# A decoder layer on eight cores: Wo, Wr, Wkf and Wvf multiplied in whole fp32, shifts turned on TensorE, two layernorm steps on ScalarE, and new orders

## The chip, the cores and the metric

The kernel runs on the 8 cores of one Trainium2 chip. The batch of 32 elements is divided, four per core, and every core runs the same program on its own four elements, with no exchange between cores. The metric is the device time of one execution in microseconds (us), which is that of the slowest core. Engines are named as in the profile: PE (TensorE matmul), PEld (TensorE weight load), DVE (VectorE), ACT (ScalarE), POOL (GpSimd), SP (SyncE, which issues most DMAs).

## What is computed

Per element, x has 256 tokens of 256 channels. Three blocks follow each other, each with a residual and a layernorm (without scale or shift):

```python
q, k, v = heads(x @ Wq.T + bq), heads(x @ Wk.T + bk), heads(x @ Wv.T + bv)        # 16 heads of 16
s = (q @ Wq_lsr) @ (k @ Wk_lsr).T / sqrt(32)                                      # per head, low rank 32
y = softmax(causal(s)) @ v
x = layernorm(x + y @ Wo.T + bo)                                                  # attention
a = softmax((x @ wq.T) @ (ctx @ wk.T).T / sqrt(32)); a = where(mask == 0, 0, a)   # 120 context tokens
x = layernorm(x + swapped(a @ (ctx @ wv.T)) @ proj.T + proj_b)                    # cross attention
xr, xk = mu_r * x + (1 - mu_r) * previous(x), mu_k * x + (1 - mu_k) * previous(x)
x = layernorm(x + sigmoid(xr @ Wr.T) * (relu(xk @ Wk.T) ** 2 @ Wv.T))             # FFN; its Wk, Wv are Wkf, Wvf below
```

## The kernel before, in words

**Steps and orders.** The work of an element n is a list of named steps: `q`, `k`, `v` (projections), `S` and `T` (scores), `PV`, `z` (Wo), `xt` (transpose of x1), `kx`, `vx`, `sc`, `g`, `zz` (cross attention), `xx` (transpose of x2), `kf`, `rf`, `vf` (FFN). Each engine runs its own list in strict order, written by hand in the tables `SP_ORDER`, `PE_ORDER`, `ACT_ORDER`, `DVE_ORDER` and `POOL_ORDER`: `S2.3` is step S of element 2, part 3. The lists interleave the elements, so that element 1's scores run beside element 0's FFN. A step waits on semaphores for its inputs and for the buffer that it overwrites; behind a waiting step its whole engine waits. `lsr`, `fold`, `bias`, `wx`, `c`, `pb` are steps done once, which fold weights and biases. `warm` steps are matmuls on a tile of zeros (`idle`), whose result nobody reads.

**Products in parts.** fp32r matmuls take one record each, but keep fewer bits. So for `q`, `k`, `v`, `z`, `kf`, `rf`, `vf` weight and activation are each split into a high part (cast to fp32r) and a low part (the rest), and three products are added: high x high, high x low, low x high. Of the activations ACT makes the high part (`xhi`, `yhi`, `xkhi`, `xrhi`, `sq`) and POOL or DVE the low one (`xlo`, `ylo`, `xklo`, `xrlo`, `klow`); DVE splits the weights once (`weight`, lines 889 and 892). A product is 12 matmuls of 256 columns (lines 480 and 489). The products of the cross attention are whole fp32 already, where the trace shows two records per matmul.

**Scores.** q and k in parts go to `parts`, from where `spread` (line 341, six DMAs for each of q and k, 12 per element) lays them out in `stack`, 48 rows for each pair of heads, with rows of constants (edges) below. `S` computes a chunk of scores into one of two wide PSUM tiles (`ps_wide`, 4 or 8 heads per chunk, six chunks per element, of these two narrow ones with 8 matmuls of 128 columns and four wide ones with 4 of 256); DVE takes the row maxima (`max`, line 957). When the three chunks of a half (8 heads) are done, `neg` negates them and splits them in two parts, and turns them in blocks of 32 (line 976). They are then written to DRAM (`maxima`, line 350) and read back (`shift`, line 359) as two more rows of `stack`. `T` computes the same scores turned, with the shift already subtracted (53 rows instead of 51), ACT takes their exponential (`exp`, line 725), and `PV` multiplies with v. `stack` has three slots (`RING`).

**PSUM.** All other products use two banks, `ps_m0` and `ps_m1`, in turn in the order of PE's list: a step may start once the step two before it has been read. A `warm` step takes a bank too.

**Layernorm.** DVE computes sum, statistics and variance + eps; POOL raises to the power -0.5 (`dev`, line 1140); DVE normalises (`norm`, line 1043), for all three norms of the element.

## Time and profile before

| | |
|---|---|
| three runs | 168.72, 170.09 (median), 175.65 us |
| profiled execution, its own time | 171.4 us |
| its span on the slowest core (7) | 169.2 us |
| spans of the eight cores | 164.2 to 169.2 us, mean granted clock 0.941 to 0.972 |
| busy on core 7 | PE 139.9 (83%), PEld 112.2, DVE 119.7 (71%), ACT 64.5 (38%), POOL 40.4 us |
| DMA | 14.00 MB, mean 83 GB/s |

The span is from the first to the last instruction of a core; the time of the execution has about 2 us more around it. Busy shares are averages over a filling phase, a dense middle and a long thin end, so they say little until they are read by stretch. The chain of waits follows back from the last instruction what released each step. PE records are pipelined: the length of one overlaps the next, and the distance between two starts is what a matmul costs in a row of them.

### The profile page before, as it was taken

To read this page: it belongs to the slowest core of one execution; us is meant where nothing else is said; L and a number is where in the kernel's file an instruction comes from. 1 tells how busy PE (TensorE), PEld (TensorE's weight loads), DVE (VectorE), ACT (ScalarE), POOL (GpSimd) and SP (SyncE) were. 2 spreads that over 40 slices of the span, in tenths; PEclk is the share of its full clock that TensorE was granted. 3 is DMA by queue.
4 is the path that set the end of the run, shared out by engine and by line. 5 is a ranking of instruction groups with operands and counts; after the bars stand their busy time and mean duration, and the time that the engine had idled before them with its cause. 6 is when DMAs were issued, how large, how long until landed. Compare 5 with 4: busy or idle time off the path is not lost.

```text
span 169.2 us, 3564 instructions; the slowest of 8 cores (164.2 to 169.2 us)
## 1 busy us (share of the span) xinstructions
PE 139.9 (83%) x1300; PEld 112.2 (66%) x1300; DVE 119.7 (71%) x279; ACT 64.5 (38%) x121; POOL 40.4 (24%) x51
## 2 busy tenths in 40 slices
PE   0469299999299999999799999999978967889930
PEld 0459288678268675886567878697847956767830
DVE  3143921789347596777789978879998877788752
ACT  3101330201262560527524577754756116602500
POOL 0083323000110400301051215340181712511001
PEclk9999858999956995999999999999999999999996
DMA  4893467667967401064600030000100100110101
GB/s 79 210 269 88 143 187 187 99 167 201 248 155 205 90 10 31 10 188 122 166 12 0 4 99 1 8 4 14 52 2 20 46 2 0 33 35 0 62 0 62
DMA packets 12970, 14.00 MB, mean 83 GB/s; under 512 B 3770, under 2 KB 9786, under 8 KB 12923
## 3 DMA queue, kind: packets, MB, share of 16 engines
q1 hardware_dynamic: 12761, 13.28, 29.5%
q0 software_dynamic: 192, 0.49, 1.8%
q8 instruction: 10, 0.16, 0.5%
q14 instruction: 7, 0.06, 0.1%
HBM read 6.30 MB, written 1.18 MB: 44 GB/s over the span
## 4 chain that ended last, share of the span: by engine, by line
PE 35%; issue 22%; DVE 16%; DMA 10%; POOL 9%; ACT 4%; SPq 2%; POOLq 1%; DVEq 0%; ACTq 0%
PE ps_m L480 8%; PE ps_m L489 6%; PE ps_wide L523 5%; DVE row_max L957 5%; DMA stack<-shift_dram 4%; PE ps_o L570 2%; DMA yu<-in_lsr 2%; DMA stack<-parts 2%; POOL rstd L1140 2%; PE ps_wide L536 2%; PE ps_m L441 2%; PE ps_m L603 2%; DMA shift_dram<-shift_turned 2%; ACT p L725 2%; POOL yT_lo L822 2%
## 5 line engine op out<-in xcount | busy, mean ns | idle before, releaser
L957 DVE TENSOR_REDUCE row_max<-ps_wide 128x4 f32<-128x1024 f32 (+1 forms) x24 | 28.7, 1211 | 4.6 <-PE ps_wide L536 4.4
L523 PE MATMUL ps_wide<-stack 53*128 53x256 f32 (+3 forms) x256 | 27.6, 315 | 4.8 <-DMA stack<-shift_dram 3.1
L725 ACT ACTIVATE p<-ps_wide 128x1024 f32<-128x1024 f32 x24 | 24.3, 1026 | 15.6 <-PE ps_wide L536 15.5
L523 PEld LDWEIGHTS ps_wide<-stack 53*128 53x128 f32 (+1 forms) x256 | 18.6, 191 | 12.5 <-issue 7.0
L1140 POOL TENSOR_TENSOR rstd<-var,neg_half 128x2 f32<-128x2 f32 x12 | 9.2, 765 | 38.2 <-DVE var L1012 38.0
L816 POOL TENSOR_TENSOR xT_lo<-x_in,xT_hi 128x512 fp32r<-128x512 f32 x4 | 5.3, 1314 | 35.2 <-ACT xT_hi L680 35.2
L570 PE MATMUL ps_o<-p,v_pad 128*32 128x256 f32 (+1 forms) x256 | 13.2, 352 | 0.0
L666 PE MATMUL ps_m<-idle 128*128 128x256 bf16 x80 | 10.3, 273 | 2.3 <-DVE sum L1019 1.1
L822 POOL TENSOR_TENSOR yT_lo<-y32T,yT_hi 128x512 fp32r<-128x512 f32 x4 | 5.2, 1301 | 25.0 <-ACT yT_hi L731 25.0
L935 DVE SCALAR_TENSOR_TENSOR parts<-ps_m,bq_fold,parts 128x256 fp32r<-128x256 f32 x8 | 3.5, 473 | 10.5 <-ACT parts L688 10.5
L570 PEld LDWEIGHTS ps_o<-p,v_pad 128*32 128x32 f32 x256 | 7.8, 117 | 4.1 <-issue 0.9
L666 PEld LDWEIGHTS ps_m<-idle 128*128 128x128 bf16 x80 | 7.2, 98 | 4.3 <-DVE sum L1019 1.3
L480 PE MATMUL ps_m<-xT_hi,hi_Wq 128*128 128x256 f32 x16 | 6.1, 379 | 4.7 <-POOL xT_lo L816 3.1
L1003 DVE BATCH_NORM_STATS2 bn<-sum 128x6 f32<-128x256 f32 x24 | 9.0, 417 | 0.3
L828 POOL TENSOR_TENSOR x_res<-x_res,c 128x512 f32<-128x512 f32 x4 | 5.1, 1278 | 16.0 <-DMA x_res<-in_x 16.0
L688 ACT ACTIVATE parts<-ps_m,cols 128x256 fp32r<-128x256 f32 x8 | 3.4, 471 | 14.4 <-DMA stack<-parts 8.4
L688 ACT ACTIVATE parts<-ps_m,bq_fold 128x256 fp32r<-128x256 f32 x8 | 3.4, 471 | 13.1 <-PE ps_m L480 13.1
L1043 DVE TENSOR_SCALAR sum<-sum,mv,rstd 128x256 f32<-128x256 f32 x16 | 5.9, 408 | 3.0 <-POOL rstd L1140 3.0
L935 DVE SCALAR_TENSOR_TENSOR parts<-ps_m,cols,parts 128x256 fp32r<-128x256 f32 x8 | 3.5, 478 | 5.8 <-ACT parts L688 5.8
L480 PEld LDWEIGHTS ps_m<-xT_hi,hi_Wq 128*128 128x128 f32 x16 | 4.1, 254 | 5.4 <-issue 3.3
L775 ACT COPY x2T<-ps_m 128x512 f32<-128x512 f32 x4 | 2.3, 587 | 13.6 <-PE ps_m L468 13.6
L986 DVE STREAM_TRANSPOSE yu<-ps_o 128x512 f32<-128x512 f32 x8 | 5.7, 708 | 1.4 <-PE ps_o L570 1.4
(152 smaller groups left out, 369.6 us busy)
## 6 DMA issues: line engine op xcount, KB each, us to landing
stack<-parts SPq DMA_DIRECT2D x48, 128.0 KB, 3.0
x_in<-in_x_turned SPq DMA_DIRECT2D x4, 256.0 KB, 6.7
p<-in_weights SPq DMA_DIRECT2D x2, 512.0 KB, 8.3
x_res<-in_x SPq DMA_DIRECT2D x4, 256.0 KB, 3.1
out_x<-sum SPq DMA_DIRECT2D x8, 128.0 KB, 1.8
p<-in_weights SPq DMA_DIRECT2D x1, 768.0 KB, 9.5
p<-in_weights SPq DMA_DIRECT2D x2, 256.0 KB, 3.6
w_whole<-in_weights SPq DMA_DIRECT2D x1, 512.0 KB, 5.8
```

The lines of the kernel that those rows point to most:

```text
L480: last = nc.tensor.matmul(bank[:, a * T:(a + 1) * T], ww, ss, start=(e == 0), stop=(e == len(terms) - 1))
L489: last = nc.tensor.matmul(bank[:, j * C:(j + 1) * C], ss, ww, start=(e == 0), stop=(e == len(terms) - 1))
L523: nc.tensor.matmul(target[:, at_h:at_h + width], stack[slot_of(n)][r0:r0 + rows_n, left, h // 2, rows_at:rows_at + P], stack[slot_of(n)][r ...
L570: last = nc.tensor.matmul(ps_o[VW * j:VW * (j + 1), half, at_g + T - width:at_g + T], v_pad[slot_of(n)][:, tile, h, :], p[:, c, at_h:at_h ...
L666: nc.tensor.matmul(bank[:, 0:2 * P], idle[:, 0:P], idle[:], start=True, stop=True)
L688: last = nc.scalar.activation(parts[s][:, 0, a, :], bank[:, a * T:(a + 1) * T], ACT.Identity, bias=bias[a])
L725: nc.scalar.activation(p[:, c, :], wide_of("T", n, c)[:], ACT.Exp).then_inc(exp_done[c], 1)
L822: ops.tensor_tensor(yT[1][:], y32T[:], yT[0][:].bitcast(F32), ALU.subtract).then_inc(g_["yT_lo"], 1)
L935: last = nc.vector.scalar_tensor_tensor(parts[s][:, 1, a, :], bank[:, a * T:(a + 1) * T], bias[a], parts[s][:, 0, a, :].bitcast(F32), op0= ...
L957: nc.vector.tensor_reduce(row_max[:, half, :, j0:j0 + nj, tile], wide_of("S", n, c)[:].rearrange("p (g j w) -> p g j w", j=nj, g=2), AX_X, ...
L1003: last = nc.vector.bn_stats(bn[i][:, j, :], src[:, j, :])
L1140: nc.gpsimd.tensor_tensor(rstd[i][:], var[i][:], neg_half[:], ALU.pow).then_inc(rstd_done[i], 1)
```

## The change

- **Products.** Wo, Wr, Wkf and Wvf stay whole in `w_whole`; `z`, `kf`, `rf` and `vf` are 4 matmuls of 256 columns in fp32 (`rows_out`, `tokens_out`) on whole activations. The steps `yhi`, `ylo`, `xkhi`, `xklo`, `xrhi`, `xrlo`, `klow` and four `weight` steps go; Wvf is halved in place (`wvf`). The square of relu is taken by ACT alone (`ksq`). `c` has two products instead of four.
- **Shifts.** `neg` no longer turns in blocks; PE turns the 128x32 tile (`turn`, into a ps_m bank), DVE copies it out (`turnc`), and SP issues four DMAs from SBUF to `stack`. The way over DRAM goes.
- **First element.** q0 and k0 are written in two halves to `ps_o` and `ps_wide1` instead of the ps_m banks, split and spread half by half, in 24 DMAs instead of 12. The channels are laid out so that a half holds 8 heads.
- **Layernorm.** The first and second norm of every element are applied by ACT (`norm` in `ACT_ORDER`), for which POOL computes minus mean and its product with rstd; the third (`fin`) stays on DVE.
- **Context.** One buffer per element for ctxT, kxT and vx, without waits for reuse.
- **Orders.** All five tables are new, as is the order of the weight loads. There are 144 `warm` matmuls instead of 80, 28 of them before `q1`, 40 behind `vf3`.

```diff
-    warm15.4 warm12.4 xx3 warm13.4 warm1.4 warm5.4 warm8.4 warm9.4 warm16.4 warm18.4 warm0.4 kf3 rf3 warm2.4 vf3
+    xx3 warm26.8 warm24.8 warm7.4 kf3 rf3 vf3 warm27.8 warm1.4 warm6.4 warm19.4 warm11.4 warm0.4 warm13.4 warm9.4
+    warm10.4
...
-        SPLIT = ("Wq", "Wk", "Wv", "Wo", "Wr", "Wkf", "Wvf")
+        SPLIT = ("Wq", "Wk", "Wv")
...
-        w_whole = sb("w_whole", [P, 2, KC, C])
+        w_whole = sb("w_whole", [P, 6, KC, C])
+        wT = {name: w_whole[:, i] for i, name in enumerate(("Wo", "Wxv", "Wp", "Wr", "Wkf", "Wvf"))}
...
+        def half_of(what, n, a):
+            if n == 0:
+                return ps_o[:, a, 0:T] if what == "q" else ps_wide[1][:, 512 * a:512 * a + T]
+            return bank_of(what, n)[:, a * T:(a + 1) * T]
...
-            def load_shift(n, half):
-                sp.wait_ge(shift_saved[slot_of(n)][half], dma_count(n, 1))
+            def load_shift(n, half):
+
                 sp.wait_ge(v_["shift_turned"], 2 * n + half + 1)
...
+                    for i in range(NT):
+                        r0, s0 = 64 * g + ONES_ROW, 16 * g + 8 * i
+                        sp.dma_start(stack[slot_of(n)][r0:r0 + 2, 0, half::2, i * P:(i + 1) * P].bitcast(F32),
+                                     shift_turned[s0:s0 + 8, half, :]) \
+                            .then_inc(shift_loaded[slot_of(n)][half], 16)
...
+            def turn(n, half):
+
+                bank = bank_free("turn", n, half)
+                pe.wait_ge(v_["shift_lo"], 2 * n + half + 1)
+                nc.tensor.transpose(bank[0:BLOCK, 0:P], shift_parts[:, half].rearrange("p e w j -> p (e w j)").bitcast(F32), ident) \
+                    .then_inc(filled["f_turn"], 1)
...
+            def tokens_out(bank, src, w):
+
+                for j in range(NT):
+                    for k in range(KC):
+                        last = nc.tensor.matmul(bank[:, j * C:(j + 1) * C], src[:, k, j * P:(j + 1) * P], wT[w][:, k, :],
+                                                start=(k == 0), stop=(k == KC - 1))
                 return last
...
+            def normalised(n, i, tiles):
...
+                act.wait_ge(neg_mr_done[i], shifted_before(n, i) + 1)
...
+                    last = nc.scalar.activation(dst[:, j, :], src[:, j, :], ACT.Identity, bias=neg_mr[i][:, j:j + 1],
+                                                scale=rstd[i][:, j:j + 1])
...
+            def turnc(n, half):
+                dve.wait_ge(filled["f_turn"], 2 * n + half + 1)
                 if n:
+                    dve.wait_ge(shift_loaded[slot_of(n - 1)][half], dma_count(n - 1, 4))
+                nc.vector.tensor_copy(shift_turned[:, half, :], bank_of("turn", n, half)[0:BLOCK, 0:P]) \
                     .then_inc(v_["shift_turned"], 1)
...
+                if shifted(n, i):
+                    nc.gpsimd.tensor_scalar(neg_mean[i][:], mv[i][:, :, 0], -1.0, None, ALU.mult) \
+                        .then_inc(neg_mean_done[i], 1)
+                    pool.wait_ge(rstd_done[i], n + 1)
+                    pool.wait_ge(neg_mean_done[i], shifted_before(n, i) + 1)
+                    nc.gpsimd.tensor_tensor(neg_mr[i][:], neg_mean[i][:], rstd[i][:], ALU.mult).then_inc(neg_mr_done[i], 1)
```

SP's queue from the load of x of element 2 on, before. The first 24 spreads are those of elements 0 and 1:

```order
L331 DMA x_in<-in_x_turned 128x2x256
L341 DMA stack<-parts 16x4x512 x24
L350 DMA shift_dram<-shift_turned 4x32x32
L324 DMA w_whole<-in_weights 128x4x256
L369 DMA ctxT<-in_ctx_turned 128x2x120
L331 DMA x_in<-in_x_turned 128x2x256
L359 DMA stack<-shift_dram 2x1024 x2
L310 DMA p<-in_weights 128x6x256
L350 DMA shift_dram<-shift_turned 4x32x32
L341 DMA stack<-parts 16x4x512 x6
```

The same place now:

```order
L356 DMA x_in<-in_x_turned 128x2x256
L370 DMA stack<-parts 16x4x256 x24
L391 DMA ctxT<-in_ctx_turned 128x2x120
L373 DMA stack<-parts 16x4x512 x12
L382 DMA stack<-shift_turned 2x4x128 x4
L391 DMA ctxT<-in_ctx_turned 128x2x120
L356 DMA x_in<-in_x_turned 128x2x256
L388 DMA x_res<-in_x 128x2x256
L373 DMA stack<-parts 16x4x512 x6
L382 DMA stack<-shift_turned 2x4x128 x4
L373 DMA stack<-parts 16x4x512 x6
L348 DMA w_whole<-in_weights 128x4x256
```

The first 24 spreads are of element 0 alone, half as wide, and 12 of element 1 follow; only then come the four shift DMAs. The write to `shift_dram` is gone, and x of element 3 and the weights stand behind the shifts instead of ahead of them.

ACT's list for the last element, from the transposed x2 on, before (`r_tanh` is reused as xk, `dx` as xr):

```order
L775 COPY x2T<-ps_m 128x2x256
L781 CAST xk_hi<-r_tanh 128x512
L786 CAST xr_hi<-dx 128x512
L791 ACTIVATE k_relu<-ps_m 128x512
L796 ACTIVATE k_act_hi<-k_relu 128x512
L803 ACTIVATE r_tanh<-ps_m 128x512
```

Now, with the step ahead of it:

```order
L835 ACTIVATE r_tanh<-ps_m 128x512
L845 ACTIVATE x<-sum,neg_mr,rstd 128x256 x2
L823 COPY x2T<-ps_m 128x2x256
L829 ACTIVATE k_relu<-ps_m 128x512
L859 ACTIVATE k_act<-k_relu 128x512
L835 ACTIVATE r_tanh<-ps_m 128x512
```

The casts of xk and xr are gone; the norm of x2 has moved in, and the square writes the whole activation.

PE's list now, from kf of element 2 to its end (`square` is the identity, `x` is x2, `dx` is xr, `idle` are the fillers):

```order
L514 MATMUL ps_m<-xk,w_whole 128x256 x4
L677 MATMUL ps_m<-w_whole,a_nrm 120x256 x2
L522 MATMUL ps_m<-w_whole,dx 128x256 x4
L686 MATMUL ps_m<-g_sb,vx 128x256 x2
L522 MATMUL ps_m<-w_whole,k_act 128x256 x4
L721 MATMUL ps_m<-idle 128x256 x24
L496 MATMUL ps_m<-square,x 128x128 x4
L721 MATMUL ps_m<-idle 128x256 x20
L514 MATMUL ps_m<-xk,w_whole 128x256 x4
L522 MATMUL ps_m<-w_whole,dx 128x256 x4
L522 MATMUL ps_m<-w_whole,k_act 128x256 x4
L721 MATMUL ps_m<-idle 128x256 x40
```

Each product is four matmuls. Before, the order there was kf2, rf2, g3, zz3, vf2, 20 fillers, xx3, 32 fillers, kf3, rf3, 4 fillers, vf3. So rf2 has moved between g3 (row 2) and zz3 (row 4), xx3 has 24 fillers ahead of it, and behind the last product stand 40.

## Rows read from the trace of the kernel before

**Rows 1.** windows; busy us of each engine and its instructions, granted clock, DMA share, GB/s.

```profile
29.20:45.90 16.70, 13.21 (x123) 10.13 (x123) 12.25 (x20) 2.89 (x8) 0.00 (x0) 1.00 0.74 178
45.90:53.30 7.40, 7.25 (x44) 5.83 (x44) 4.56 (x9) 3.54 (x7) 1.27 (x1) 0.56 0.70 171
...
100.00:124.40 24.40, 24.16 (x305) 19.09 (x301) 21.07 (x59) 16.18 (x28) 8.39 (x8) 1.00 0.09 25
```

**Rows 2.** the chain of waits, first 60 us; start us, us, what.

```profile
1.75 3.97 DMA yu<-in_lsr
...
26.41 1.43 PE ps_m L489 x12
...
31.17 2.21 DVE row_max L957 x2
...
36.30 3.00 DMA shift_dram<-shift_turned
...
39.62 6.15 DMA stack<-shift_dram
```

**Rows 3.** source line L341, the spreads' DMAs: durations min/median/max in ns, landing in us.

```profile
L341 SPq DMA_DIRECT2D stack<-parts x48: 547/583/1212, 17.0 to 80.5; - x48
...
DMA to landing us min/median/max: 2.7/3.0/8.3
```

**Rows 4.** timeline of POOL, 10 to 15 us; start us, us, instruction.

```profile
10.54 0.19 POOL L1122 MEMSET ones_row<- 1x128 f32 x1
...
14.37 0.29 POOL L1132 CAST identb<-square 128x128 bf16<-128x128 f32 x1
```

**Rows 5.** timeline of PE, 31 to 124 us; start us, us, instruction.

```profile
31.68 0.59 PE L454 MATMUL ps_m<-hi_Wo,yu 128*128 128x256 f32 x2
32.11 0.59 PE L454 MATMUL ps_m<-lo_Wo,yu 128*128 128x256 f32 x2
...
64.79 2.68 PE L570 MATMUL ps_o<-p,v_pad 128*32 128x256 f32 x32
...
72.16 0.39 PE L489 MATMUL ps_m<-hi_Wo,yT_hi 128*128 128x256 f32 x1
...
73.79 0.66 PE L523 MATMUL ps_wide<-stack 53*128 53x128 f32 x8
...
74.62 0.51 PE L523 MATMUL ps_wide<-stack 51*128 51x256 f32 x4
...
75.23 1.15 PE L593 MATMUL ps_m<-ctxT,wx_fold 128*128 128x120 f32 x8
...
122.96 1.51 PE L570 MATMUL ps_o<-p,v_pad 128*32 128x256 f32 x32
```

**Rows 6.** groups by line; busy us, mean ns of one | idle before.

```profile
L1140 POOL TENSOR_TENSOR rstd<-var,neg_half 128x2 f32<-128x2 f32 x12 | 9.2, 765 | 38.2 <-DVE var L1012 38.0
...
L1043 DVE TENSOR_SCALAR sum<-sum,mv,rstd 128x256 f32<-128x256 f32 x16 | 5.9, 408 | 3.0 <-POOL rstd L1140 3.0
...
L688 ACT ACTIVATE parts<-ps_m,bq_fold 128x256 fp32r<-128x256 f32 x8 | 3.4, 471 | 13.1 <-PE ps_m L480 13.1
...
L731 ACT CAST yT_hi<-y32T 128x512 fp32r<-128x512 f32 x4 | 2.5, 616 | 6.7 <-DVE y32T L997 6.7
```

**Rows 7.** timeline of PE from 126 us on; start us, us, instruction [idle before].

```profile
126.71 0.36 PE L480 MATMUL ps_m<-xk_hi,hi_Wkf 128*128 128x256 f32 x1 [1.18 <-DVE xk_lo L842]
...
139.70 0.60 PE L468 MATMUL ps_m<-square,sum 128*128 128x128 f32 x4
...
152.62 0.60 PE L468 MATMUL ps_m<-square,x 128*128 128x128 f32 x4
...
153.90 3.23 PE L666 MATMUL ps_m<-idle 128*128 128x256 bf16 x28 [0.24 <-ACT x2T L775]
157.05 0.38 PE L480 MATMUL ps_m<-xk_hi,hi_Wkf 128*128 128x256 f32 x1
...
160.92 0.36 PE L489 MATMUL ps_m<-hi_Wvf,k_act_hi 128*128 128x256 f32 x1 [0.37 <-DVE k_act_lo L1084]
```

442 lines of the change are left out of this document (222 added, 220 removed).

## The prediction, made before the changed kernel had run

> **What bounds the kernel now.** I read the windows first, then the first 46 us of the chain of waits, then PE's timeline, because each stretch has another limit. Until 45.9 us the kernel fills its pipeline: in 29.2 to 45.9 PE is busy for 13.2 of 16.7 us and DVE for 12.3 [rows 1], and the chain runs through DVE's first row maxima, a write of the shifts to DRAM (3.00 us) and their way back into the stack (6.15 us) [rows 2]. From 45.9 to 124.4 PE is the bound: its busy time fills the windows (24.16 of 24.40 us, DVE 21.07, ACT 16.18) [rows 1]. From 124.4 on the work is one long chain of small steps per batch element; PE then also carries fillers (matmuls on `idle`, 28 in 3.23 us [rows 7]).
>
> So I cut the 169.2 us span of core 7 into four: 45.9 to the first T chunk, 78.5 to the end of the last PV (124.4), 10.75 to the end of z3 (135.15), 34.05 to the end. The profiled execution took 171.4 us; the median of the three runs is 170.09, 1.3 below.
>
> **Stretch 1, the filling.** The low-rank factors land at 5.72 [rows 2]; they are now issued before Wq instead of behind it, so about 0.8 earlier (between 0 and 2, the queue of 256 KB that stood ahead). Sixteen fillers run from about 1.3 us, and q0 starts at about 10.4. The low parts of q0's first half are ready about 12.6 (two 0.47 us steps [rows 6], with DVE's copy of the bias ahead). The spread of element 0 is now 24 DMAs instead of 12, at 0.58 plus 0.03 us each on SP's queue [rows 3]. The first score chunk needs the first 18: 12.6 + 18 x 0.615 = 23.7, plus a landing of 2.9 is 26.6. But PE is later: c0 stands right behind k0 and waits for the constants, which POOL needs 4.1 us for (10.54 to 14.66) [rows 4] and which now stand behind xT_lo of element 1 (done about 14.4): 18.5. Behind that PE has c0, 8 fillers, q1, wx0 and k1, some 9.4 us partly at the lower clock: first S chunk at 27.9 (before 29.2).
> DVE then does two maxima of 1.2 (half of 2.21 [rows 2]) to 30.95; klo1 must wait until the k half of the old spread has left `parts` (24 x 0.615 + 2.9 = 30.3), then ACT 0.84 and DVE 0.88: 32.1. One more maximum and the two `neg` steps: 33.7. PE turns, DVE copies behind one more maximum: 35.2. On SP the six DMAs of spread1.1, released at 32.1, run to 35.8; the four shift DMAs, which replace the write to and the read from DRAM, take 2.4 and land 2.9 later: T0 at 41.2. The shifts no longer queue behind x3 and the whole weights, which move behind them. **Stretch 1: 41.2, minus 4.7.** Best 38.5 (spreads cost nothing), worst 45.5 (below).
>
> **Stretch 2, PE's work.** A split product is 12 matmuls, and z takes 73.79 - 72.16 = 1.63 us with its filling [rows 5]. The fp32 product of c with Wo shows what a whole one costs: the pairs start 32.11 - 31.68 = 0.43 apart [rows 5], so four matmuls of 256 columns are 1.72 against 1.43 for 12 split ones back to back [rows 2], 0.119 each: **plus 0.29 per product**, 16 of them. At the lower of the clock's two levels, 1.2 instead of 2.4 GHz (45.9 to 53.3 was granted 0.56 [rows 1]), it would be twice that.
> The Trainium skill's page "FP8 and Floating Point Precision", TensorE Precision Notes, has a true fp32 product as 4 passes: by that, an estimate, 4 x 4 x 0.119 = 1.90, plus 0.48 each; with the 14 that lie on the path the time would be 2.6 us above mine. The 0.43 of the row is 3.6 passes, and I take the row.
> Between T0 and PV3.1 the order now holds six products (+1.74); one more wide and one more narrow chunk, since two S chunks moved behind T0 (0.61 and 0.83 [rows 5], +1.44); vx3 (+1.0); v2 moved ahead of T0 (-1.6); seven turns. No row shows a turn; the nearest is the transpose of x, four of 128x128 in 0.60 [rows 7], so between 0.14 and 0.28; I take 0.25, +1.75. Together +4.3. Against it: T0 now follows PE work without the 3 us gap, after which PE ran at 0.56 until 53.3 (about 2.5 us lost), and the second slow piece (one PV 2.68 against 1.51 [rows 5], with its neighbour 1.5 lost) has no wait before it that the change removes; I let it stand at 1.0. Waits for a DMA or DVE were 1.4 and stay at 0.5. **Stretch 2: 78.5 + 4.3 - 2.5 - 0.5 - 0.9 = 78.9.** DVE, at 86% there, loses the two layernorm steps (16 of 0.41 us [rows 6]), xk_lo, k_act_lo and three weight splits, so it can't take over. ACT loses three casts per element (0.62 [rows 6]) and gains four norm passes of 0.47.
>
> **Stretch 3.** Before: vx3, kf1, g2, zz2, rf1, vf1, z3, with PE idle 1.18 ahead of kf1 for xk_lo [rows 7]. Now without vx3 (-1.0), with four whole products (+1.16), no xk_lo (-1.2) and rf1 between g2 and zz2, which covers a wait of 0.6 (I count 0.1): **9.6, minus 1.15.** z3 no longer needs yhi (0.62 [rows 6]) and ylo; they were hidden, since z3 stands behind vf1 on PE.
>
> **Stretch 4, the chain of element 3.** sum1 no longer waits for x3 of element 1 on DVE (-0.65). Norm 0: POOL adds neg_mean and neg_mr behind rstd (0.77 [rows 6]). No row shows them; a POOL memset of two columns bounds them below at 0.10 [rows 4], rstd above at 0.77; I take 0.17 each, near the memset, since they are plain multiplications; the ACT pair is 0.84 against DVE's 0.73 [rows 6]: +0.45. rf2 moved between g3 and zz3: +0.15 net. xx3 waits for gate2 (the bank of vf2) and then for 20 fillers of 0.12: zz3 + 5.4 instead of zz3 + 4.43 [rows 7]: +0.95, in which the second norm is hidden. From xx3 to kf3 4.43 us pass now [rows 7]; xk_hi, xk_lo and mixr ahead of it go: -1.5. kf3 to vf3, 3.87 [rows 7], becomes 1.85 + 1.72: -0.3, because rf3 now covers relu and the square. vf3 itself +0.29. The 40 fillers behind vf3 end about 1 us before the last store. **Together -0.6: 33.4.**
> The Trainium skill's page "ScalarE: Activation LUTs", What ACT_TABLE_LOAD costs, adds 93 ns for each per-partition operand, and a norm on ACT has two where the 0.47 us row has one: by that, as an estimate, the one norm on the path costs 0.1 to 0.2 more than my sum has.
>
> **Sum:** 41.2 + 78.9 + 9.6 + 33.4 = 163.1 against 169.2, minus 6.1. The profiled execution would be 165.3; the median 170.09 - 6.1 = **164.0**. Its own range, from 2.5 either way in stretch 1, 2 in stretch 2 and 1.5 in the rest, is 160 to 168.
>
> **Rivals.**
> *The filling gains nothing.* The doubled spreads crowd SP's queue and the DMA engines. The longest landing of such a piece was 8.3 us [rows 3]; with that for the k half the first S chunk is near 32 and T0 near 45.5: 167.4, a median of 168.3, no change. For it speaks the DMA share 0.74 of 29.2 to 45.9 [rows 1]; against it that the pieces are half as large. Chance 0.18.
> *The turn holds PE (slower).* A turn stands in PE's strict order, waits for DVE's last maximum and both neg steps, and holds one of only two ps_m banks until DVE's copy. Before, this wait was on SP. DVE is at 86% in the dense stretch and a maximum takes 1.2 us, so a turn may cost 1.6 us each: 8 x 1.6 = 12.8, a median of 176.8. It decides from (6.1 + 3.4) / 8 = 1.2 us per turn. Against it: in the order each turn stands two or more steps behind the last S chunk of its half. Chance 0.12.
> *A larger gain.* T0 at 38.5 and no slow piece left: 159.4 for the median. For it: once primed, PE has no gap of over 1 us before stretch 4. Chance 0.12.
> That the products don't turn into four whole fp32 ones is excluded by the order, which shows x4 on `w_whole`.
>
> **The numbers.** The forecast has 0.58, and the rest is above. This measurement can tell about 2% from no change, so faster means below 166.7. Of the forecast 0.55 lies below it, with 0.12 of the larger gain: 0.67. Within 2%: 0.18 + 0.03 = 0.21. Slower: 0.12. The range 159 to 170 holds the forecast, the hidden gain and part of the larger one, and leaves out mainly the slow turn.
>
> **What would show it.** Stretch 1 is right if T0 (first matmuls that read `stack` with 53 rows) starts near 41 and the first maximum near 28.5; it is wrong if SP still issues spreads then. The product is right if eight records of w_whole start 0.215 apart. The turn is right if PE's idle time ahead of it and of its bank's next user is under 0.3 each; over 1.2 the slower rival has it. The clock is right if the granted share is 1.00 from T0 to 60 us. Stretch 4 is right if xx3 starts 5.4 after zz3 and kf3 3.0 after that. What would break the whole: another wait in stretch 2, where I have let a strictly ordered PE run with 0.5 us of waits in all.

## The result, and the profile after

The changed kernel takes **180.69 us** in the median (179.91 to 183.41), the kernel before 169.41 in the same comparison: a ratio of **1.065, with an interval of 1.052 to 1.078**. I had forecast 164.0. The profiled execution took 180.4 us with a span of 178.5 on its slowest core, against 171.4 and 169.2 before; all eight cores are slower. In some executions the cores of one die, or of both, show a lower granted clock and take longer; below, a second figure called "clean" is the median of the other executions, and of the three rows of the table with a star, profiled in such an execution, only what shows on both dies is used.

The spans and granted clocks of four of the cores after the change:

```profile
core: us from the first to the last instruction, mean granted TensorE clock
core 0: 178.5 us, clock 0.924
core 1: 173.7 us, clock 0.951
core 3: 173.8 us, clock 0.941
core 7: 174.6 us, clock 0.941
```

Four lines of the page after the change (busy time; the span in 40 slices of 4.46 us), and two of the page before (slices of 4.23 us):

```profile
PE 157.1 (88%) x1304; PEld 120.9 (68%) x1304; DVE 102.5 (57%) x243; ACT 65.5 (37%) x125; POOL 35.4 (20%) x60
PE   7973597599999909999889999999999996899995
PEclk9999759755999975699999999999999999999999
DMA  4872464733282760026403400010000300010101
```
```profile
PE   0469299999299999999799999999978967889930
PEclk9999858999956995999999999999999999999996
```

PE is busier than before (157.1 us against 139.9), DVE and POOL are less busy, and ACT is about as busy, as meant. What catches the eye is the single 0 in PE's row (near 64 us), where before there was work, and three stretches at the lower clock.

Cut where the prediction cut, on the slowest core of each kernel (us): to the first T chunk 45.9 before and 49.7 after (forecast 41.2); to the end of PV3.1 78.5 and 86.2 (forecast 78.9); to the end of z3 10.75 and 9.0 (forecast 9.6); to the end 34.05 and 33.6 (forecast 33.4). The slowest core was 7 before and is 0 now. **The last two stretches came out as forecast to 0.6; the first missed by 8.5 and the second by 7.3.**

Since the slowest core changes from execution to execution, I also took the mean over the eight cores of the profiled execution, with PE's idle time and its loss to the clock (busy time x (1 - granted clock), summed over windows of 1 us). This is the table that the experiments are read by; each row is one profiled execution, and the length less idle time and clock loss is PE's work:

| mean of 8 cores, us | to first S chunk | from there to first T chunk | T0 to PV3.1: length (idle, clock loss) | rest | median of all executions (clean) |
|---|---|---|---|---|---|
| before | 28.7 | 15.2 | 77.8 (2.7, 2.9) | 44.7 | 169.4 (169.4) |
| changed | 32.0 | 13.3 | 87.8 (7.7, 4.8) | 42.6 | 180.7 (180.4) |
| whole weights early | 32.1 | 13.8 | 86.5 (5.3, 5.7) | 42.6 | 180.3 (180.3) |
| constants first | 33.0 | 14.2 | 88.8 (6.9, 6.7) | 42.6 | 182.5 (182.5) |
| POOL's order as before * | 28.0 | 19.3 | 88.7 (6.1, 7.7) | 42.7 | 184.0 (179.6) |
| spreads of element 0 whole | 31.0 | 13.1 | 89.0 (6.2, 7.7) | 42.7 | 181.2 (181.1) |
| whole spreads, whole weights early | 32.5 | 14.3 | 85.9 (6.0, 4.4) | 42.7 | 181.0 (180.9) |
| edge rows first, whole weights early * | 31.5 | 14.8 | 86.2 (3.7, 7.3) | 42.5 | 181.6 (180.2) |
| v2 behind T0, whole weights early | 32.1 | 12.6 | 86.8 (3.2, 6.9) | 42.6 | 180.4 (179.8) |
| 24 fillers between chunks, whole weights early * | 32.7 | 14.5 | 85.6 (3.9, 3.2) | 42.6 | 179.9 (179.9) |
| all transfers moved | 25.5 | 19.2 | 89.2 (3.1, 11.7) | 42.7 | 181.5 (181.3) |
| **edge rows near 9 us, whole spreads, whole weights early** | 31.7 | 14.7 | 82.5 (4.0, 2.9) | 42.6 | **175.9** (175.6) |

The kernel before, measured again beside these, had medians of 170.6 to 171.8.

So on the mean core the change costs 9.3 us (166.4 to 175.7): plus 10.0 between T0 and PV3.1, of which 3.1 is work, 5.0 idle time and 1.9 clock; plus 1.4 ahead of T0 (3.3 to the first S chunk, less 1.9 from there to T0); minus 2.1 in the tail.

**Where PE waits after the change.** PE's timeline of core 0, the three pieces with the longest idle time (in brackets), and two pieces of POOL's:

```profile
19.70 1.56 PE L476 MATMUL ps_m<-w_whole,yu 128*128 128x256 f32 x4 [4.07 <-issue]
33.38 0.50 PE L569 MATMUL ps_wide<-stack 51*128 51x256 f32 x4 [1.86 <-DMA stack<-parts]
66.92 2.03 PE L658 MATMUL ps_m<-w_whole,ctxT 128*120 128x256 f32 x4 [4.19 <-issue]
```

```profile
19.17 0.29 POOL L1178 CAST identb<-square 128x128 bf16<-128x128 f32 x1
19.64 2.32 POOL L1155 DMA_DIRECT2D stack<-in_edges  x4 [0.18 <-issue]
```

The first is c0, which waits for POOL's constants (the last of them ends at 19.46). The second is the first score chunk. The third is vx0. "Issue" means that the profile shows no releaser; the code has vx0 wait for the whole Wxv and Wp, and SP's queue shows when they were asked for:

```profile
55.44 4.43 SPq L373 DMA_DIRECT2D stack<-parts  x6
59.91 0.59 SPq L348 DMA_DIRECT2D w_whole<-in_weights  x1
```

They stand behind the k half of element 2's spread, and landed 6.9 us after the issue, when PE had been idle for 4.2 us. On the eight cores this wait is 4.2 to 6.1 us. Part of the 6.9 us may be another transfer's: POOL had issued two DMAs of edge rows at 57.8 and 58.4 us, and in a later run, where the last edge rows lay 13 us back (core 1, all transfers moved), the same 512 KB landed in 4.0 us. No turn appears among the waits of any core.

The clock, in windows of core 0 (start and end, length, busy us of PE, PEld, DVE, ACT, POOL, granted clock, DMA share, GB/s):

```profile
34.00:44.00 10.00, 10.00 (x61) 8.15 (x57) 6.22 (x9) 2.13 (x6) 0.00 (x0) 0.50 0.41 134
45.00:60.00 15.00, 14.70 (x174) 11.26 (x174) 9.94 (x15) 6.41 (x12) 3.37 (x4) 1.00 0.49 146
65.00:75.00 10.00, 8.08 (x65) 4.91 (x65) 4.46 (x9) 3.04 (x5) 0.00 (x0) 0.51 0.04 13
```

From T0 to vx0 no core loses anything to the clock; all of the 4.8 us between T0 and PV3.1 lie behind the wait for the whole weights. The low piece (a stretch at the lower of the clock's two levels) at 34 to 44 us lies ahead of T0, on this core alone at that length, and PE had no idle time in it.

**The first score chunk** waits for a spread that was issued at 23.8 us and landed 9.5 us later. The landings of element 0's spreads on core 0, of those issued up to 18 us, and of those near 22 to 24.5:

```profile
DMA to landing us min/median/max: 2.0/2.1/2.2
...
DMA to landing us min/median/max: 3.0/4.1/9.5
```

Between the two groups POOL issued four DMAs of edge rows (19.64 above). The chunk needs two of these as well, and the last of them landed at 32.2 us (29.6 to 32.2 on the eight cores), 1.2 ahead of the chunk.

### The profile page after: what moved, and what is told of

It is laid out like the page before. It is cut to its first block, busy times and chain, and to the rows that moved or that the text cites. A ratio compares the mean times of both kernels' runs of the same rounds, so it can differ in the third digit from the quotient of the medians.

```text
span 178.5 us, 3559 instructions; the slowest of 8 cores (173.7 to 178.5 us)
## 1 busy us (share of the span) xinstructions
PE 157.1 (88%) x1304; PEld 120.9 (68%) x1304; DVE 102.5 (57%) x243; ACT 65.5 (37%) x125; POOL 35.4 (20%) x60
## 4 chain that ended last, share of the span: by engine, by line
PE 59%; SPq 14%; DVE 8%; DMA 7%; issue 7%; ACT 2%; POOL 1%; DVEq 0%; POOLq 0%; ACTq 0%
PE ps_wide L569 10%; PE ps_m L522 9%; PE ps_m L721 6%; SPq L370 6%; PE ps_o L622 6%; DMA stack<-parts 5%; PE ps_m L531 4%; SPq L373 4%; PE ps_wide L582 4%; SPq L382 4%; PE ps_m L514 3%; PE ps_m L507 3%; PE ps_m L658 2%; PE ps_m L677 2%; DMA stack<-shift_turned 2%
## 5 line engine op out<-in xcount | busy, mean ns | idle before, releaser
L569 PE MATMUL ps_wide<-stack 51*128 51x128 f32 (+3 forms) x256 | 29.0, 328 | 4.1 <-DMA stack<-parts 1.9
L781 ACT ACTIVATE p<-ps_wide 128x1024 f32<-128x1024 f32 x24 | 24.1, 1023 | 14.2 <-PE ps_wide L582 14.1
L569 PEld LDWEIGHTS ps_wide<-stack 51*128 51x128 f32 (+1 forms) x256 | 19.8, 203 | 11.7 <-issue 7.4
L721 PE MATMUL ps_m<-idle 128*128 128x256 bf16 x144 | 20.7, 301 | 1.7 <-DVE idle L916 1.0
L721 PEld LDWEIGHTS ps_m<-idle 128*128 128x128 bf16 x144 | 14.7, 107 | 6.5 <-DVE idle L916 1.0
L622 PE MATMUL ps_o<-p,v_pad 128*32 128x256 f32 (+1 forms) x256 | 13.3, 354 | 0.1
L745 ACT ACTIVATE parts<-ps_m,bq_fold 128x256 fp32r<-128x256 f32 x6 | 2.5, 470 | 22.1 <-DMA stack<-parts 11.7
L845 ACT ACTIVATE x<-sum,neg_mr,rstd 128x256 f32<-128x256 f32 x8 | 4.4, 592 | 15.2 <-POOL neg_mr L1193 15.2
L658 PE MATMUL ps_m<-w_whole,ctxT 128*120 128x256 f32 x16 | 5.3, 462 | 4.3 <-issue 4.2
L514 PE MATMUL ps_m<-xk,w_whole 128*128 128x256 f32 x32 | 7.9, 389 | 0.1
L522 PE MATMUL ps_m<-w_whole,k_act 128*128 128x256 f32 x32 | 7.8, 387 | 0.0
L522 PE MATMUL ps_m<-w_whole,dx 128*128 128x256 f32 x32 | 7.7, 385 | 0.0
L522 PE MATMUL ps_m<-w_whole,y32T 128*128 128x256 f32 x32 | 7.7, 382 | 0.0
L582 PE MATMUL ps_wide<-mask_s,identb 64*64 64x128 bf16 (+1 forms) x96 | 6.9, 278 | 0.0
```

The costliest lines, as they stand in the source:

```text
L514: last = nc.tensor.matmul(bank[:, a * T:(a + 1) * T], wT[w][:, k, a * P:(a + 1) * P], src[:, k, :], start=(k == 0), stop=(k == KC - 1))
L522: last = nc.tensor.matmul(bank[:, j * C:(j + 1) * C], src[:, k, j * P:(j + 1) * P], wT[w][:, k, :], start=(k == 0), stop=(k == KC - 1))
L569: nc.tensor.matmul(target[:, at_h:at_h + width], stack[slot_of(n)][r0:r0 + rows_n, left, pair_of(h), rows_at:rows_at + P], stack[slot_of(n ...
L582: last = nc.tensor.matmul(o, identb[r, 64 * half:64 * half + 64], mask[r, 0:n, :], start=False, stop=True, skip_group_check=True)
L622: last = nc.tensor.matmul(ps_o[VW * j:VW * (j + 1), half, at_g + T - width:at_g + T], v_pad[slot_of(n)][:, tile, h, :], p[:, c, at_h:at_h ...
L658: last = nc.tensor.matmul(bank[0:M, 0:C], ctxT[n][:, kc, :], wT["Wxv"][:, kc, :], start=(kc == 0), stop=(kc == KC - 1))
```

## The experiments

**First set: one transfer or order at a time.** Each is an edit of an order string (or of the spread) in the changed kernel; [+step] marks a step put in, [-step] one taken out.

```diff
 SP:   spread0.3 [+whole0] ctx0 spread1 ...   spread2.1 [-whole0] shift1
```


> The changed kernel with one transfer moved: the whole Wxv and Wp (512 KB) are issued right behind the first element's spreads, near 30 us, instead of behind those of element 2, near 60 us. Theory (the late weights): vx0 no longer waits (4.2 to 6.1 us on the cores), PE keeps the high clock from 62 to 76 us, and the time falls by 6 to 8 us, to 173 to 175; spread1 lands some 2 us later, hidden. Rival (another wait takes its place, since z0, the turns and the shifts of the next elements are as late): PE waits elsewhere in 60 to 90 us and the time stays at 178 to 181.

Measured: 180.28 us, ratio to the kernel before 1.057 (1.049 to 1.065). The wait at vx0 is gone on every core, and the time is the same. On cores 0, 1 and 5 the piece from T0 to vx0 still takes 17.4 to 18.8 us, now without idle time but with 5.1 to 6.8 us lost to the clock; on the other five it takes 12.9 to 13, and PE stops 3 us later instead. ACT's and PE's timeline of core 4 there:

```profile
62.02 0.84 ACT L745 ACTIVATE parts<-ps_m,cols 128x256 fp32r<-128x256 f32 x2 [4.28 <-DMA stack<-parts]
62.75 1.94 ACT L781 ACTIVATE p<-ps_wide 128x1024 f32<-128x1024 f32 x2
```
```profile
63.82 0.50 PE L569 MATMUL ps_wide<-stack 51*128 51x256 f32 x4 [3.06 <-ACT p L781]
```

khi3 (ACT's high part of k of element 3) cannot write `parts` before the k half of element 2 has left it; two exp passes stand behind khi3 on ACT, and PE's next chunk needs their banks. POOL's edge rows of slot 2 run into this spread too. The wait's cause was the one named; the time was the rival's, as another wait or the low clock took its place.

```diff
 POOL: xlo0 [-xlo1] consts0 [+xlo1] rows1 rows0 xlo2 ...
```


> The changed kernel with POOL's constants ahead of the low part of x of element 1, the edge rows where they were. Theory (the edge rows of POOL, 4 DMAs near 19 us, delay the last spreads of element 0, whose landing grew from 2 to 9.5 us): c0 starts near 15.5 instead of 18 to 19.7 and q1 near 19.6 instead of 23.9, but the first score chunk still waits for its spreads and starts at 30 to 33; the time changes by 0 to -2 us. Rival (c0's wait and the low clock behind it set the start): the first score chunk starts near 28.5 and the time falls by 3 to 5 us.

Measured: 182.52 us, ratio 1.068 (1.058 to 1.078). c0 starts at 13.7 to 17.4, but the first score chunk at 30.6 to 34.2: c0's wait did not set it. The theory had the range of that chunk, not its cause: the spreads that it needs land 3.1 to 3.8 us before it. The chunk stands behind k1 on PE, and k1 waits 5.1 to 9.6 us on the eight cores for the parts of q of element 1, which ACT can't write before element 0's q spreads have landed; with the edge rows some 4 us earlier the longest of these take 6.9 to 9.5 us (PE of core 1):

```profile
31.02 0.58 PE L507 MATMUL ps_m<-xT_hi,hi_Wk 128*128 128x256 f32 x1 [5.57 <-DVE parts L983]
```

```diff
 POOL: xlo0 [+rows0] [-xlo1] consts0 [+xlo1] [-rows1 rows0] xlo2 [+rows1] xlo3 rows2 ...
```


> The changed kernel with POOL's order of the kernel before at the start: edge rows of slot 0 behind the first low part (near 9 us), constants, low part of element 1, of element 2, edge rows of slot 1. Theory (edge rows delay the spreads): the spreads issued at 22 to 24.5 us land within 3.5 us instead of up to 9.5, the first score chunk starts at 27.5 to 29, and the time falls by 3 to 5 us, to 176 to 178 (more than in the run with the constants alone). Rival (the doubled spreads crowd their own queue): their landing stays over 6 us and the time is that of the run with the constants alone.

Measured: 184.04 us (clean 179.62, one execution), so no gain that can be told from nothing. On core 4 the landing of the spreads issued at 18 to 24 us falls to 2.1 to 3.3 us, and the first score chunk starts at 28.0 on the mean core instead of 32.0, earlier on both dies, as the theory said. But slot 1's edge rows, now near 25 us, meet the second half of the same spreads. Landings on core 4, of those issued at 18 to 24 and at 28 to 32 us:

```profile
DMA to landing us min/median/max: 2.1/2.1/3.3
...
DMA to landing us min/median/max: 3.7/5.8/6.5
```

The fourth chunk waits for them (1.2 to 4.0 us), and T0 is no earlier (47.3 on the mean core, 45.3 in the changed kernel). The time I gave was wrong because I followed the mechanism to its first effect only.

```diff
-                        if n == 0: (two DMAs of 64 KB, one per half of the heads)
+                        (one DMA of 128 KB; parts 0 and 1 of spread0 issue nothing, 2 and 3 all)
```


> The changed kernel with the spreads of element 0 in 12 whole DMAs (128 KB) instead of 24 halves; all else as it is. Theory: on the queue 24 x 0.64 = 15.4 us (17.5 with its waits) become about 12 x 0.62 = 7.4, from 14.3 (both halves of q) to some 23; the first chunk then waits for POOL's edge rows or PE, 29 to 31 instead of 30.7 to 33.8, klo1 and spread1 come 5 to 7 us earlier, and the time falls by 2 to 5 us. Rival (the halves cost nothing since PE and DVE set the start): no change, 179 to 182.

Measured: 181.16 us, ratio 1.060 (1.049 to 1.071). The first score chunk and T0 start 1.0 and 1.2 us earlier on the mean core; between T0 and PV3.1 PE idles for 1.5 us less and loses 2.9 more to the clock. The rival's figure was met.

**Second set: two edits together, and the products.**

```diff
 SP:   whole0 behind spread0.3
 POOL: [+rows0] xlo0 [+rows1 rows2] consts0 xlo1 xlo2 xlo3 resc0 ...
```


> The changed kernel with both: the whole Wxv and Wp behind the first element's spreads, and all edge rows out of the way of the spreads (slot 0's first of all, slots 1 and 2 behind the first low part, near 9 us), the constants behind them. In the runs so far the landing of a spread was 2.1 us, and 5 to 9.5 us within some 10 us behind an issue of edge rows. Theory (edge rows hold up the spreads; the whole weights hide it between 60 and 67 us): spreads of element 0 land in 2 to 3.5 us, PE waits for neither vx0 nor the k half of element 2 (both under 1 us), T0 starts at 42 to 44 on all cores and the time falls to 168 to 172. Rival (the clock: where PE doesn't wait, it runs at the lower level anyway, as three cores did from 46 to 60 us with the early weights): waits fall as said, but the time stays at 174 to 179.

Measured: 181.62 us (clean 180.23, one execution). With the edge rows issued first of all, at 1.2 us, q0 starts at 12.5 to 13.2 us and not at 9.3 to 10.0. Idle time behind T0 halves (7.7 to 3.7), on both dies. The clock loss of 7.3 in the table is 11.3 on one die and 3.4 on the other, so the profile does not show that the idle time was traded for it; the clean time shows only that nothing was gained. The waits fell as both said; the time lies above the theory's range and the rival's.

```diff
-                tokens_out(bank, y32T, "Wo").then_inc(filled["f_z"], 1)
+                split_product(bank).then_inc(filled["f_z"], 1)   # 12 matmuls hi_Wk x lo_Wk; kf, rf, vf alike
```


> As the kernel with both transfers moved, and the 16 products with Wo, Wkf, Wr and Wvf are replaced on TensorE by 12 split matmuls each on constant data (so the output isn't the reference's); every wait, copy and buffer stays. Theory: a product of eight records takes 1.83 us with its change-over, a split one about 1.5; some 13 of 16 are on PE's path, so the time is 3.5 to 5 us below that kernel. Rival (PE isn't the bound, or the fuller stream loses it to the clock): within 1.5 us of it.

Measured: 179.03 us (clean 178.38), 1.9 to 2.6 below the kernel it was made from, whose clean time is one execution: between theory and rival. In the tail, where this run has no clock loss, the two last stretches shrink from 42.5 to 40.6.

```diff
-                tokens_out_split(bank, yT, "Wo").then_inc(filled["f_z"], 1)
+                fp32_product(bank).then_inc(filled["f_z"], 1)    # in the kernel before: 4 fp32 matmuls Wxv x Wp
```


> The kernel before, where the 16 products with Wo, Wkf, Wr and Wvf are each four fp32 matmuls on whole constant data (so the output isn't the reference's); all waits and casts of the split form stay. My step said plus 0.29 us per product, 14 on the path: plus 4, 173.5 to 175. Rival (a whole product costs as much as a split one once the next weights and change-over are counted): within 1 us of before.

Measured: 173.63 us against 170.97 (clean 170.63), ratio 1.020 (1.013 to 1.027), as my step had it. On the mean core PE's work from T0 to PV3.1 grows from 72.2 to 73.9 us for the six products there: 0.28 each, where my step had 0.29. The whole came out somewhat below the sum (3.0 instead of 4): in the tail the ten products cost only 1.3 us on the four cores that keep their clock (46.0 instead of 44.7), as PE's idle time there falls from 12.9 to 11.0. The other four cores (0, 1, 6, 7) lose another 3.3 us each in the tail, at a clock of 0.81 in a stretch where PE is nearly full; elsewhere only two cores of one run lost anything in the tail, 0.9 us at most (windows of core 0, columns as above):

```profile
135.00:140.00 5.00, 3.86 (x24) 3.24 (x23) 4.03 (x13) 3.36 (x10) 2.08 (x2) 1.00 0.00 0
145.00:150.00 5.00, 4.74 (x31) 3.68 (x30) 4.44 (x17) 0.00 (x0) 0.71 (x2) 0.81 0.02 3
```

```diff
 POOL of the kernel before: [+rows0] xlo0 [-rows0] [+rows1 rows2] consts0 ...
```


> The kernel before, with only POOL's edge rows moved: slot 0 first, slots 1 and 2 behind the first low part. Theory (edge rows hold up spreads): landings of spreads of up to 8.3 us fall to 3 to 4, the first T chunk starts 1 to 3 us earlier, and the time falls by 1 to 3 us. Rival: the loads at the start are held up instead, or the shifts through DRAM set the first T chunk alone: within 1 us of before, or 1 to 2 above.

Measured: 172.82 us against 170.97 (clean 171.4 against 170.6). The longest landing of element 1's spreads falls from 6.2 to 8.3 us on the eight cores to 2.9 to 4.6, as the theory said. But q0 starts about 2.6 us later, the first score chunk 2.0 (30.7), and T0 1.1. The rival was right: what hurts one order does not help another by being moved to the front.

**Third set: the clock, and both waits.**

```diff
 PE: T0 S1.3 turn0.1 [+warm30.8] S1 T0.2 [+warm31.8] kx0 T0.3 [+warm32.8] S1.2      (whole weights early)
```


> The run with the whole weights early, and three groups of 8 fillers (matmuls on idle, 0.96 us a group at the high clock) between the chunks behind the first T chunk: behind turn0.1, T0.2 and T0.3. Theory (the clock falls and stays down while PE runs chunks, PV and kx, and comes back with dense products of 128x128 on 256 columns; before, v2 and k3 stood there): the fillers cost 2.9 us of PE but the lower clock between T0 and vx0 (2.1 us lost on the mean of the cores, 5 to 7 where it falls) shrinks to under 1, its longest piece from 14 us to under 8; the slowest core gains 0 to 3 us. Rival (what PE runs does not matter, the clock falls after load): the pieces stay as long and the time rises by about 3, to 182 to 184.

Measured: 179.90 us, ratio 1.047 (1.036 to 1.058). From T0 to vx0 every one of the eight cores takes 16.2 us with no loss at all, where three of the eight (0, 1 and 5) had lost 5.1 to 6.8 us. Five cores of this run have a low piece ahead of T0, and such cores had been spared without fillers too; so it rests on the other three (1, 2 and 5). But the fillers make the stretch 3.3 us longer than it is without loss (12.9), and cores 1, 5 and 3 lose 6.6, 5.0 and 4.7 us behind vx0. The mechanism showed and bought little.

```diff
 PE: S0.1 [-v2] T0 S1.3 turn0.1 [+v2] S1 T0.2 ...      (whole weights early)
```


> The run with the whole weights early, and v2 back behind the first T chunk (behind turn0.1) where the kernel before has it. Theory as above (a dense product shortens the low piece): clock loss between T0 and PV3.1 falls from 5.7 to 3 us on the mean of the cores, against a wait of 1 to 1.5 us for the shift DMAs ahead of T0 that v2 covered; 177 to 180. Rival (its place doesn't matter): 180 to 183, with the same low pieces.

Measured: 180.37 us, ratio 1.048 (1.033 to 1.062). Three cores again lose 6.8 us between T0 and vx0, the others 1.7 to 3.2, so none is spared. The place of one dense product did not do it; the loss from T0 to PV3.1 did not fall (6.9 us, 5.7 with the early weights alone).

```diff
 SP:   whole spreads for element 0, whole0 behind spread0.3
```


> The changed kernel with whole spreads for element 0 (12 DMAs instead of 24) and the whole weights early. Theory: each alone moved nothing by over 1 us at the end, since the other wait stood behind it; together the spread of element 2 also lands earlier, the idle time of PE between T0 and PV3.1 falls from 7.7 us to under 4, and the time to 175 to 178. Rival (idle time is only traded against the lower clock): mean idle time falls, clock loss grows by as much, 179 to 182.

Measured: 181.04 us, ratio 1.058 (1.047 to 1.070): the rival's time, and neither's mechanism. Idle time is still 6.0 us (mostly the wait for the spread of element 2), and the clock loss did not grow (4.4).

```diff
 PE of the kernel before: S1.3 S1 q2 [+warm30.24] T0 T0.2
```


> The kernel before with 24 fillers (2.9 us at the high clock) between q2 and the first T chunk, where PE is idle for 0.9 to 3.1 us for the shifts out of DRAM and drops to the lower clock right behind it. Theory (the clock falls after such a pause): the low piece at 46 to 53 us goes, 2 to 4 us of loss saved against up to 2 us that the fillers delay T0 on cores whose shifts are early: time 0 to 3 us below before. Rival (the piece comes from elsewhere): the clock falls all the same, 1 to 2 us above before.

Measured: 176.22 us, ratio 1.027 (1.015 to 1.039): worse than the rival. T0 comes 4.8 us later on the mean core. The group also takes a place in the rotation of the ps_m banks, so that it and the products behind it wait for other readers than before. On core 0 it waited for ACT's copy of v, and vx0 behind T0 waits for 1.0 us where it had not waited:

```profile
45.04 2.79 PE L666 MATMUL ps_m<-idle 128*128 128x256 bf16 x24 [2.45 <-ACT v_pad L709]
```

A filler isn't free where banks rotate in order.

**Fourth set: all the transfers.**

```diff
 SP:   whole spreads for element 0, whole0 behind spread0.3
 POOL: xlo0 rows0 consts0 xlo1 xlo2 rows1 rows2 xlo3 resc0 ...
```


> The changed kernel with all the transfers moved: whole spreads for element 0, the whole weights behind them, and on POOL the edge rows of slot 0 behind the first low part (near 9 us), the constants, the low parts of elements 1 and 2, and then the edge rows of slots 1 and 2 together (near 25 us, when the spreads of element 0 are out and those of element 1 not yet released). Theory (each wait was only the last of several; all of them are transfers that meet edge rows or come late): first score chunk at 27 to 29 (32.0 on the mean of the cores in the changed kernel), T0 at 41 to 43 (45.3), PE idle between T0 and PV3.1 under 4 us (7.7), so that the mean core falls by 5 to 7 us and the slowest to 172 to 175. Rival (lost on the lower clock again): idle falls, but the clock loss rises by as much and the time stays at 178 to 181.

Measured: 181.45 us, ratio 1.072 (1.059 to 1.085). The first score chunk is at 25.5, 6.5 us earlier than in the changed kernel and 3 earlier than before. T0 gains only 0.6 us over the changed kernel. POOL's last four edge DMAs are issued just as SP sends element 1's spreads; here POOL's row on core 1, the landings of the spreads issued at 26 to 28 us, and PE's next long wait:

```profile
24.06 2.07 POOL L1147 DMA_DIRECT2D stack<-in_edges  x4
```
```profile
DMA to landing us min/median/max: 7.6/9.9/13.2
```
```profile
42.83 0.58 PE L529 MATMUL ps_m<-hi_Wv,xT_hi 128*128 128x256 f32 x1 [6.86 <-DVE parts L975]
```

I had put them there because I thought that these spreads would not yet be released; they were, since all had come earlier. From T0 to vx0 all cores then lose 5.2 to 9.9 us to the clock.

```diff
 PE: T0 S1.3 turn0.1 [+warm30.5] S1 T0.2 [+warm31.5] kx0 T0.3 [+warm32.5] S1.2      (all transfers moved)
```


> The same with three groups of 5 fillers (0.6 us each at the high clock) behind turn0.1, T0.2 and T0.3. With groups of 8 no core lost anything to the clock between T0 and vx0, but they cost 3.1 us. Theory: 15 still hold the clock there, at 1.9 us; the slowest core is 0 to 2 us faster than without, 171 to 174. Rival (15 are too few, or the low piece only moves behind vx0): 0 to 3 us slower than without.

Measured: 180.39 us, ratio 1.063 (1.044 to 1.082). Fifteen fillers cut the loss between T0 and vx0 from 7.8 to 4.6 us on the mean core and add 2.3 of work; the stretch takes 18.8 us instead of 19.3, and the time (clean 180.3 against 181.3) is within the spread: no gain that shows.

```diff
-                tokens_out(bank, y32T, "Wo").then_inc(filled["f_z"], 1)
+                split_product(bank).then_inc(filled["f_z"], 1)   # kf, rf, vf alike      (all transfers moved)
```


> The run with all transfers moved, with the 16 products with Wo, Wkf, Wr and Wvf as 12 split matmuls each on constant data (output not the reference's), all waits kept. In the kernel before, fp32 products cost 2.7 us in the median, in the changed one (edge rows first) split ones gave 2.6 back. Theory: with the waits out of the way the same 3 to 4 us, since PE is then the bound: 168 to 172. Rival: under 1.5 us, PE is not the bound between T0 and PV3.1.

Measured: 177.07 us (clean 176.5), 4.4 to 4.8 below the same kernel with fp32 products, somewhat more than the theory's 3 to 4. On the mean core 2.1 of it lie in the tail (42.7 to 40.6). Between T0 and PV3.1 PE's work falls by 1.0 only, and the clock loss by 2.6 (11.7 to 9.1), against 1.0 more idle time; so about 3.1 is the products' own, and the rest came with the clock.

```diff
 POOL: xlo0 rows0 rows1 rows2 consts0 xlo1 xlo2 xlo3 resc0 ...   (whole spreads, whole0 behind spread0.3)
```


> Whole spreads for element 0, whole weights behind them, and all edge rows (slots 0, 1, 2) together behind the first low part, near 9 to 12 us, so that only the q spreads of element 0 (14 to 18 us) meet them. With slots 1 and 2 near 25 us the spreads of element 1 landed after 7.6 to 13.2 us. Theory (edge rows hold up whichever spreads are issued within some 10 us of them): the spreads of element 1 land in 3 us, the wait of 5 to 7 us before v2 is under 2, the first score chunk stays before 30 and T0 comes at 41 to 43 (44.7); T0 to PV3.1 keeps its clock loss. Slowest core 174 to 178 with a loss of 8 to 10 us to the clock. Rival (other transfers hold them): landings of 6 us and over stay for element 1.

Measured: **175.91 us** (174.35 to 177.43, clean 175.57), 4.8 below the changed kernel. It is still 4.1 above the kernel before beside it (171.79), or 7.5 above that one's clean time (168.06), which is a single execution. Edge rows issued at 9 to 12 us meet the spreads of element 0, whose longest landing is 7.1 to 12.4 us on the eight cores, so that the first score chunk comes at 31.7 and not before 30. The spreads of element 1, on core 1, land at once again:

```profile
DMA to landing us min/median/max: 2.7/3.2/3.5
```

From T0 to vx0 all eight cores take 12.9 us with no loss. On all of them a low piece of 7 to 14 us now lies ahead of T0 (between 25 and 41 us). T0 itself came later than expected (46.4, not 41 to 43), as the spreads of element 0 were held up and this low piece was not foreseen. The gain is behind T0: between T0 and PV3.1 the mean core idles 4.0 us instead of 7.7 and loses 2.9 instead of 4.8. The run that differs from this one in POOL's order alone (whole spreads, whole weights early) idled 6.0 and lost 4.4, and its clean time is 5.3 us longer.

```diff
 PE: T0 S1.3 turn0.1 [+warm30.8] S1 T0.2 [+warm31.8] kx0 T0.3 [+warm32.8] S1.2      (edge rows as in the run above)
```


> The same with three groups of 8 fillers between the chunks behind T0 (behind turn0.1, T0.2 and T0.3). Theory (dense matmuls between the chunks hold the clock; idle time and low clock were the two causes): T0 to vx0 takes 16.2 us on every core without loss, the slowest core is 2 to 5 us faster than without them, 170 to 174, which would be level with the kernel before. Rival (the low piece only moves behind vx0): as without, or 1 to 3 us slower.

Measured: 179.45 us, 3.5 above the run without. T0 to vx0 takes 16.2 us on every core, as expected, but with no loss left to prevent there the fillers are pure cost: the theory missed what the run above had already removed.

## Why the prediction was wrong, point by point

**Two steps failed, the landing of element 0's spreads and the whole weights moved at no cost, and the term for the clock in stretch 2 with the second.**

*The landing of element 0's spreads (stretch 1).* I took 2.9 us behind the 18th DMA. The DMAs went out about as forecast (0.64 us apart, the 18th at 23.8), but it and the two before it took 4.1 to 9.5 us to land, so the first score chunk stood at 33.4 on the slowest core and 32.0 on the mean one, not 27.9. That is 5.5 of the 8.5 us that stretch 1 missed by; the other 3.0 lie between this chunk and T0 on core 0, which lost 5.1 us to the clock there. On the mean core that part took 13.3 us, as forecast. What I had left out was on another queue: POOL's order now has four edge DMAs behind the constants, near 19 us. Runs with the edge rows elsewhere bear it out: spreads issued away from them landed in 2.1 to 3.5 us, those within some 10 us behind them in up to 6.5 (two edge DMAs, core 4) and 13.2 (four, core 1; the 512 KB of whole weights were out there too, but had landed before the slowest of these spreads was issued). The longest landing of 8.3 us in the kernel before [rows 3] was the same thing: there POOL issued two at 25.7 and 26.2, and with these moved away the longest was 4.6. But no run in which the first chunk came early brought T0 forward by more than 1.2 us, so the landing is not the whole of stretch 1. I had used that row as the worst case without asking what made it, and so gave the right outcome for this stretch ("the filling gains nothing", first chunk near 32, T0 near 45.5) only 0.18. On the mean core it is what happened, 32.0 and 45.3. Its reason, the doubled spreads, was not it: with 12 whole spreads the chunk came 1.0 us earlier and the landings stayed at up to 11.1.

*The whole weights (stretch 2).* The prediction says that the shifts no longer queue behind them, "which move behind them", and costs it at nothing. It never names who waits for the moved transfer. vx0 does, for 4.2 to 6.1 us on every core. It could be had from the order alone: the issue stands behind spread2.1, and PE has 12.9 us of work from T0 to vx0. Instead of 0.5 us of waits in all, PE idles 7.7 us from T0 to PV3.1. The wait alone is not the price, though: with it removed another takes its place or the clock falls, and the time stayed. On the slowest core the 7.3 us that stretch 2 missed by are some 5.8 of idle time and 1.9 of clock loss, less 0.5 of work (6.7, 3.9 and 75.6 us on core 0, against 1.8, 5.0 and 71.8 on core 7 before and what I added and took off).

*The clock.* I gave back 3.0 us in stretch 2, because T0 follows work without a pause. At its own place this held: there is no pause, and from T0 to vx0 no core lost anything (the 1.00 of 45 to 60 us above). But the mean loss between T0 and PV3.1 rose from 2.9 to 4.8 us, all of it behind the wait at vx0 that I had at nothing. And as a rule the step "no gap, so no low clock" was wrong: the slowest core lost 5.1 us between the first S and the first T chunk with PE never idle, and in the kernel with early whole weights the clock fell on core 0 at 47 us, with PE idle for only 0.3 us in the ten before.

**What was right.** The work, in the main: plus 3.1 us on PE from T0 to PV3.1 on the mean core and 3.8 between the slowest ones, forecast 4.3, with the products at 0.28 each; most turns fill 0.21 us, where I had 0.25. The shorter way of the shifts: from the first S to the first T chunk 13.3 us on the mean core, before 15.2. z1 starts at 102.24 and the next instruction at 104.07, and rf3 to vf3, back to back, takes 1.73, beside my 1.72:

```profile
102.24 1.99 PE L522 MATMUL ps_m<-w_whole,y32T 128*128 128x256 f32 x8
104.07 1.05 PE L648 MATMUL ps_m<-ctxT,wx_fold 128*128 128x120 f32 x8
...
166.52 1.99 PE L514 MATMUL ps_m<-xk,w_whole 128*128 128x256 f32 x8
168.35 1.89 PE L522 MATMUL ps_m<-w_whole,dx 128*128 128x256 f32 x8
170.08 1.89 PE L522 MATMUL ps_m<-w_whole,k_act 128*128 128x256 f32 x8
```

The Trainium skill's page "FP8 and Floating Point Precision", TensorE Precision Notes, counts four passes for a true fp32 product; with 0.119 us for a pass, as the split matmuls start here, that gave my estimate of 1.90, and the trace is below it. Four passes would fit the 1.73 if one took 0.108; what one takes, no run here shows. In the tail xx3 stands 3.0 ahead of kf3, as forecast, and kf3 3.6 ahead of vf3, but 6.0 behind zz3 and not 5.4; the tail is 2.1 us shorter although the products cost about as much there. POOL's minus mean took 0.44 us in the median, not 0.17, and its product with rstd 0.20. A norm on ACT took longer than I had it:

```profile
L845 ACT ACTIVATE x<-sum,neg_mr,rstd x8: 584/592/602, 105.1 to 162.9; 128x256 f32<-128x256 f32 x8
```

This is 0.59 us, and my row had 0.47 for one operand. The step of 0.12 is near the 93 ns for each per-partition operand of the Trainium skill's page "ScalarE: Activation LUTs", What ACT_TABLE_LOAD costs. The tail as a whole still came out within 0.2.

**The rivals.** The slower rival had the sign and the wrong cause: PE's idle time ahead of every turn is 0.0 us on all eight cores, and 0.3 at most behind one. The chance of 0.12 for slower rested on that one mechanism. Two things that I had priced at nothing, a transfer moved late and a second queue, did it together. That the outcome lay on its side was luck, not insight.

**What adds up, and what stays open.** Moving transfers gives back some 3.5 to 5 of the 11 us (the last but one run): 4.8 against the changed kernel, which was measured in a comparison of its own, and 3.5 by the clean distances to the kernel before beside each (11.0 and 7.5). By the runs with split products some 3 to 4 us are the products themselves (1.9 to 2.1 in the tail and 1.0 to 1.7 between T0 and PV3.1). The rest, about 3, would be the extra chunks and turns in the dense stretch and the low clock; that is a remainder and not shown by a run of its own, and I can't split it further, as the low pieces moved whenever anything else did. Why the clock falls on a core whose PE is full, and on three of eight cores in the same program, no run here settles. With 24 dense fillers between the chunks it stayed high at their place on all eight cores, with 15 it did not, and neither gained time.

## What to carry to other kernels

When an order changes, list every transfer that moved later and write beside it who waits for it and when that one is ready; a move that is costed at nothing needs the name of its cover. A longest landing in a row is a question, not a bound: look for what was issued on the other queues just ahead of it. And when several transfers and a clock limit one stretch, taking one wait away shows the next and not the gain, so move them together, or compare idle time and clock loss separately on all cores.
